# Linear attention: key-value sums held in PSUM on four column strips, turned for the outputs

## The edit

The sums are made with the values (32 columns of `vt`) as weights and the key features (64 columns) as moving data, one matmul for each head, the heads spread over the four strips of 32 output partitions of `psD`. `psD` is set to zero once and every matmul adds to it, so it holds the sums of all tiles so far. ScalarE copies it to `sums` in SBUF after each tile, TensorE turns the two blocks of 128 x 128 of that into `psA`, and VectorE copies the result to `state` with two copies in place of the two additions. The turning stands between the projection of the tile before and the outputs. The last tile makes no sums.

```diff
@@ -1986,6 +1986,7 @@
         vt = sb("vt", [P, 2, H, 32])
         state = sb("state", [P, 2, H, 32])
         oT, rden = sb("oT", [P, 4 * P]), sb("rden", [P, H, 1])
+        sums = sb("sums", [P, 2, 2 * P])
         heads, aT = sb("heads", [P, H, DH]), sb("aT", [P, KC, P])
         wo = sb("wo", [P, KC, D])
         ob, xb = sb("ob", [P, D]), sb("xb", [P, 2, D])
@@ -2026,9 +2027,10 @@
                 link(nc.vector.tensor_tensor(pr[:], pt[:], pp[:, 0, :], ALU.subtract))
                 link(nc.vector.tensor_copy(pp[:, 1, :], pr[:]))
                 link(nc.vector.tensor_tensor(pp[:, 2, :], pr[:], pp[:, 1, :], ALU.subtract))
+                nc.vector.memset(psD[:], 0.0).then_inc(s.made, 1)
                 nc.vector.memset(fw[STACK:STACK + 3, :], -1.0).then_inc(s.made, 1)
 
-        with stage(nc, name, "in0 in1 f_ready f_exp a_ready a_masked d_ready d_added num_ready v_moved o_out "
+        with stage(nc, name, "in0 in1 f_ready f_exp a_ready a_masked d_ready d_out d_turned state_in num_ready v_moved o_out "
                              "turn_ready inverted divided back_ready back_out proj_ready normed based added stats") as (block, s):
             stacks_in = (s.in0, s.in1)
             per_load = 2 * (STACK_LOADS + 16)
@@ -2056,7 +2058,6 @@
                 pe.sem_inc(s.f_exp, 3)
                 pe.sem_inc(s.a_masked, 2)
                 pe.sem_inc(s.num_ready, 2)
-                pe.sem_inc(s.d_added, 2)
                 pe.sem_inc(s.added, 2)
 
                 def features(t, j, u):
@@ -2086,23 +2087,37 @@
                             if n == 3:
                                 last.then_inc(s.a_ready, 1)
 
-                def tile_sums(t, j):
+                def tile_sums(t, j, first):
+                    if not first:
+                        pe.wait_ge(s.d_out, t)
                     pe.wait_ge(s.f_exp, t * 6 + (6 + 3))
-                    pe.wait_ge(s.d_added, t * 2 + 2)
                     pe.wait_ge(s.v_moved, t + 1)
-                    for p in range(PAIRS):
-                        last = nc.tensor.matmul(psD[:, p * 2 * VW:(p + 1) * 2 * VW], kf[:, j % 2, 2 * p:2 * p + 2, :],
-                                                vt[:, j % 2, 2 * p:2 * p + 2, 0:VW], start=True, stop=True)
+                    for b in range(2):
+                        for pair in range(PAIRS):
+                            h, strip, blk = 2 * pair + b, pair % 4, pair // 4
+                            last = nc.tensor.matmul(psD[32 * strip:32 * strip + 32,
+                                                        blk * P + b * MF:blk * P + (b + 1) * MF],
+                                                    vt[:, j % 2, h, :], kf[:, j % 2, h, :],
+                                                    start=False, stop=True, skip_group_check=True)
                     last.then_inc(s.d_ready, 1)
 
-                def outputs(t, j):
+                def state_turned(t, j):
+                    pe.wait_ge(s.d_out, t + 1)
+                    pe.wait_ge(s.a_masked, t * 4 + (4 + 5))
+                    for k in range(2):
+                        last = nc.tensor.transpose(psA[:, 0, k, :], sums[:, j % 2, k * P:(k + 1) * P], m.ident[:])
+                    last.then_inc(s.d_turned, 1)
+
+                def outputs(t, j, first):
                     pe.wait_ge(s.a_masked, t * 4 + 6)
-
+                    pe.wait_ge(s.v_moved, t + 1)
 
                     for h in range(H):
 
                         nc.tensor.matmul(psN[32 * (h % 4):32 * (h % 4) + 32, h // 4, :], vt[:, j % 2, h, :],
                                          a[:, h, :], start=(h < 4), stop=False, skip_group_check=True)
+                    if not first:
+                        pe.wait_ge(s.state_in, 2 * t)
                     for h in range(H):
                         last = nc.tensor.matmul(psN[32 * (h % 4):32 * (h % 4) + 32, h // 4, :],
                                                 state[:, j % 2, h, :], qfT[:, j % 2, h // 2, :],
@@ -2151,12 +2166,14 @@
                     next_features(3)
                     if not first:
                         turned_back(t - 1)
-                    tile_sums(t, j)
+                    if not last:
+                        tile_sums(t, j, first)
                     next_features(4)
                     next_features(5)
                     if not first:
                         projection(t - 1)
-                    outputs(t, j)
+                        state_turned(t - 1, j - 1)
+                    outputs(t, j, first)
 
                 pe.wait_ge(stacks_in[0], per_load)
                 for u in range(6):
@@ -2183,12 +2200,18 @@
                     act.wait_ge(s.back_ready, t + 1)
                     nc.scalar.copy(aT[:].rearrange("p k n -> p (k n)"), psM[:, 0:D]).then_inc(s.back_out, 1)
 
+                def sums_out(t, j):
+                    act.wait_ge(s.d_ready, t + 1)
+                    nc.scalar.copy(sums[:, j % 2, :], psD[:, 0:2 * P]).then_inc(s.d_out, 1)
+
                 def tiles(turn, first):
                     for j in range(BODY):
                         t = turn * BODY + j
                         for u in range(6):
                             if u == 4 and (j >= 2 or not first):
                                 back_out(t - 2)
+                            if u == 4 and (j or not first):
+                                sums_out(t - 1, j - 1)
                             half, kind = u // 3, u % 3
                             act.wait_ge(s.f_ready, t * 6 + (u + 1))
                             if u == 0:
@@ -2254,6 +2277,15 @@
                     nc.vector.tensor_tensor(m.xn[:, t, :], psM[:, D:2 * D], xb[:, j % 2, :], ALU.add)\
                         .then_inc(s.added, 1)
 
+                def state_in(t, j):
+
+                    dve.wait_ge(s.d_turned, t + 1)
+                    for b in range(2):
+                        rows = slice(64 * b, 64 * b + 64)
+                        nc.vector.tensor_copy(state[rows, (j + 1) % 2, b::2, 0:VW],
+                                              psA[rows, 0, 0:2].rearrange("p k (a v) -> p (k a) v", v=32)[:, :, 0:VW])\
+                            .then_inc(s.state_in, 1)
+
                 def turns(turn, first):
                     for j in range(BODY):
                         t = turn * BODY + j
@@ -2266,16 +2298,8 @@
                                     .then_inc(s.a_masked, 1)
                             if half == 0 and (j or not first):
                                 divisors(t - 1, j - 1)
-                        dve.wait_ge(s.d_ready, t + 1)
-
-                        for b in range(2):
-
-                            rows, cols = slice(64 * b, 64 * b + 64), slice(VW * b, VW * b + VW)
-                            nc.vector.tensor_tensor(state[rows, (j + 1) % 2, b::2, 0:VW], state[rows, j % 2, b::2, 0:VW],
-                                                    psD[rows, 0:PAIRS * 2 * VW].rearrange(
-                                                        "p (a b) -> p a b", a=PAIRS)[:, :, cols],
-                                                    ALU.add).then_inc(s.d_added, 1)
                         if j or not first:
+                            state_in(t - 1, j - 1)
                             added(t - 1, j - 1, first and j == 1)
 
                 turns(0, True)
```

## What the kernel has to compute

```python
def step(carry, inp):
    ksum, kv = carry
    q, k, v = inp                      # exp features of queries and keys; values
    ksum = ksum + k
    kv = kv + k[..., :, None] * v[..., None, :]
    num = jnp.einsum('bhmd,bhm->bhd', kv, q)
    den = jnp.einsum('bhm,bhm->bh', q, ksum)
    return ((ksum, kv), (num, den))
...
attn = num / den[..., None]
main = attn @ out_w + out_b
res = main + x
```

## Baseline

| what | value |
|---|---|
| median of 3 runs | 3839.11 us (3817.53 to 3842.03) |
| the profiled execution's own time | 3805.84 us |
| its span in the profile | 3804.1 us |
| TensorE matmul, weight load, busy | 3143.0 us (83%), 2057.8 us (54%) |
| VectorE, ScalarE, GpSimd busy | 2573.2 us (68%), 2013.4 us (53%), 566.0 us (15%) |
| first and last of the sums' matmuls (L2094) | start at 419.3 us and 730.8 us |

### Its profile

The page is one execution under the profiler, slowest core; times in us unless marked ns, Lnnn a source line. Parts: engine busy times, 40 slices in busy tenths (PEclk is TensorE's granted clock), DMA queues, the critical chain, the costliest instruction groups (busy, mean ns, idle before and its releaser), DMA issues. The chain is left out here.

```text
span 3804.1 us, 80199 instructions
## 1 busy us (share of the span) xinstructions
PE 3143.0 (83%) x29414; PEld 2057.8 (54%) x29414; DVE 2573.2 (68%) x4399; ACT 2013.4 (53%) x4179; POOL 566.0 (15%) x591
## 2 busy tenths in 40 slices
PE   3958699729329996869999999999999999718998
PEld 2932588619229996524444444444444444418998
DVE  5656244577665554488878988888888875375654
ACT  3726244218214442207777777777777767504443
POOL 0310011213024332300000000000000000004442
PEclk7979799859659998959999999999999989858999
DMA  6414777345423332420001000100000000204342
GB/s 219 147 61 134 87 81 81 34 139 177 139 70 101 106 87 62 185 71 10 11 14 26 17 18 11 27 19 18 11 18 11 6 10 2 70 20 135 95 106 42
DMA packets 219630, 254.65 MB, mean 67 GB/s; under 512 B 21856, under 2 KB 181600, under 8 KB 219104
## 3 DMA queue, kind: packets, MB, share of 16 engines
q1 hardware_dynamic: 198368, 221.50, 22.4%
q0 software_dynamic: 20992, 29.42, 3.8%
HBM read 171.86 MB, written 78.97 MB: 66 GB/s over the span
## 5 line engine op out<-in xcount | busy, mean ns | idle before, releaser
L1869 DVE TENSOR_REDUCE attn_pmax<-attn_psS 128x2 f32<-128x1024 f32 (+3 forms) x1152 | 1288.6, 1135 | 211.3 <-PE attn_psS L1763 132.3
L1847 ACT ACTIVATE attn_prob<-attn_psS 128x512 f32<-128x512 f32 (+3 forms) x2304 | 1167.1, 562 | 483.1 <-PE attn_psS L1782 362.0
L1807 PE MATMUL attn_psO<-attn_prob,causal_values 128*17 128x256 f32 (+2 forms) x8464 | 676.2, 392 | 15.4 <-ACT attn_oT L1853 15.3
L1757 PE MATMUL attn_psS<-causal_K,causal_Q 50*128 50x512 f32 (+3 forms) x2304 | 582.6, 500 | 60.9 <-DVE attn_pmax L1869 47.2
L1782 PE MATMUL attn_psS<-causal_Q,causal_K 50*128 50x512 f32 (+3 forms) x2304 | 508.5, 432 | 19.7 <-ACT attn_prob L1847 17.9
L1757 PEld LDWEIGHTS attn_psS<-causal_K,causal_Q 50*128 50x128 f32 x2304 | 231.0, 193 | 515.9 <-issue 337.8
L1782 PEld LDWEIGHTS attn_psS<-causal_Q,causal_K 50*128 50x128 f32 x2304 | 242.9, 189 | 108.4 <-ACT attn_prob L1847 59.6
L1723 POOL MEMSET causal_Q<- 2x1024 f32 x64 | 60.5, 945 | 1497.7 <-PE attn_psS L1788 1453.0
L1807 PEld LDWEIGHTS attn_psO<-attn_prob,causal_values 128*17 128x17 f32 x8464 | 141.7, 95 | 253.4 <-issue 121.8
L2264 DVE TENSOR_TENSOR favor_a<-favor_psA,favor_mask 128x512 f32<-128x512 f32 x128 | 82.4, 686 | 132.5 <-PE favor_psA L2084 132.4
L697 PE MATMUL top_b_x_psG<-top_b_x_aTp,top_b_x_w1p 128*128 128x320 f32 x768 | 134.5, 311 | 3.0 <-DVE top_b_x_w1p L901 3.0
(11 more groups left out here) (658 smaller groups left out, 4934.0 us busy)
## 6 DMA issues: line engine op xcount, KB each, us to landing
x_normed<-in_L_ffn_w SPq DMA_DIRECT2D x32, 1024.0 KB, 6.5
qk_pairs<-causal_split_parts SPq DMA_DIRECT2D x32, 512.0 KB, 2.7
tokens<-x_normed SPq DMA_DIRECT2D x12, 1024.0 KB, 10.0
qk_parts<-favor_split_parts SPq DMA_DIRECT2D x32, 384.0 KB, 2.7
favor_qs<-qk_parts SPq DMA_DIRECT2D x96, 128.0 KB
favor_ks<-qk_parts SPq DMA_DIRECT2D x96, 128.0 KB
causal_Q<-qk_pairs SPq DMA_DIRECT2D x192, 64.0 KB, 2.3
causal_K<-qk_pairs SPq DMA_DIRECT2D x192, 64.0 KB, 2.3
```

The lines of the kernel that those rows point to most:

```text
L1757: mm = nc.tensor.matmul(psS[:, banks[b], 0:w], Q[n % QR][stack, p, qt * P:(qt + 1) * P], K[stack, ring, p, 0:w], start=True, stop=c < i, s ...
L1807: mm = nc.tensor.matmul(psO[32 * h:32 * h + DH + 1, q0:q1], V[:, kt, g * G + h, :], prob[:, prob_unit(n, kt) % PR, h, q0:q1], start=first, ...
L1847: nc.scalar.activation(prob[:, k % PR, 2 * p + b, q0:QB], psS[:, banks_of[ev][b], q0:QB], ACT.Exp, scale=DH ** -0.5).then_inc(s.st_done, 1)
L1869: nc.vector.tensor_reduce(pmax[:, n % 2, qt * G + 2 * p:qt * G + 2 * p + 2, c], psS[:, banks_of[ev][0]:banks_of[ev][0] + 2, 0:w], AX.X, AL ...
```

## On the chip

The edit saved 0.74% of the run time.

The changed kernel takes 3804.24 us in the median of 20 runs (3766.2 to 3842.1), the kernel before 3824.54 us over 20 runs of its own. The ratio of after to before is 0.9926, with a 95% interval of 0.99 to 0.9952: faster by 0.74%, or 28 us of 3824.5 (18 to 38). The ratio leaves a few disturbed runs out, so it isn't the quotient of the two medians.

A forecast was written before the change was run, and what follows sets the result against it. The prediction took TensorE to bound the kernel where the change acts. 1.80 - 0.9 - 0.3 - 0.05 = 0.55 us a tile, times 32, saves 18 us; with the median put a little lower still, 3817 us, range 3797 to 3834.

The forecast's parts named there:

- TensorE bounds the tiles, and what leaves it leaves the time: In the linear attention's tiles TensorE is busy 305.21 of 310.00 us; instructions removed from it come off the time.
- The new sums take 0.9 us, bounds 0.5 and 1.0: On TensorE, 32 matmuls with 32-column weights on four strips take 0.9 us a tile in place of 1.80 us.
- The turning costs 0.3 us of TensorE: Two added transposes a tile take 0.3 us of TensorE, after a pair of the same shape at 0.27 us.
- 0.05 us of waiting for the state: State matmuls wait 0.05 us a tile for transposes and two VectorE copies, which just fit behind the masked-product matmuls.
- The copy on ScalarE is free: ScalarE's extra copy of the sums in each tile falls in its idle time; no cost was counted.
- The sum: Saving a tile in the linear attention: 1.80 - 0.9 - 0.3 - 0.05 = 0.55 us, times 32 = 18 us.
- within 1%: The whole kernel's time changes by no more than 1% either way; chance 0.83.
- The median before stood high: Earlier whole-kernel runs scatter over 25 us with their median near the top, so the new median was put a little lower.
- The way to the other side, a floor near 60 ns for each small matmul: Sums on strips take 1.9 us, copies to state come 0.4 us late: +0.8 us a tile with transposes, 3865 us.

## Afterwards

### Why the prediction was right or wrong

The main cause of the measured gain is the new form of the sums of keys times values, with neighbouring matmuls on different strips. On TensorE, which bounds the linear attention, the 16 instructions with 128-column weights took 1.80 us a tile. The 32 with 32-column weights, spread over four strips of output partitions, take 0.59 us. With this form alone, and no accumulation in PSUM, a tile took the same 9.00 us (9.91 before) and the kernel 0.9891 of its former time (0.9836 to 0.9947). With the same matmuls ordered strip after strip the sums took 1.32 us and a tile 9.74 us, and by its time alone the kernel couldn't be told from the one before (0.9979, interval 0.9942 to 1.0015).

One instruction of the new form holds its strip for 56 ns, and one of the old form took 112 ns. So 32 of the new in a single line would be 1.79 us, as long as 16 of the old: the whole gain of the new form is that the strips run side by side.

The runs' times agree once the granted clock is allowed for. One slope of time against mean granted clock, fitted through 43 runs of four kernels with a level for each, leaves a scatter of 2.0 us. At a clock of 0.89 the levels are 3829.5 us before, 3830.3 with the accumulation alone, 3820.8 strip after strip, and 3797.3 with the strips and no accumulation (4 runs). These are estimates; the largest difference comes out 2 or 3 us too large, as a shorter stage at full clock also lowers the mean clock.

Point by point:

- **TensorE bounds the tiles, and what leaves it leaves the time: right.** Its time a tile, from one copy of a tile's outputs on ScalarE to the next, fell by 0.91 us, and 31 steps of that are 28 us, the 0.74% measured (28 us, 18 to 38).
- **The new sums take 0.9 us, bounds 0.5 and 1.0: this is the step that failed in size.** They take 0.59 us, and start 0.09 us later behind the transposes ahead of them. The prediction leaned on the state matmuls, 31 ns each with 128 moving columns, and took it that the weight loads might keep the price there with 64. They don't: the sums' matmuls come at 0.59 us / 32 = 18 ns each. In the trace four start within 20 ns, one for each strip by the program's order, and the next four 56 ns later (80 ns in the first round). The state matmuls have the same weights and twice the columns, and their fours start 109 ns apart: half the columns is half the time. The Trainium skill, page "TensorE: Matmul & The Clock Gate", section "Part 3: Packing small matmuls — row/col tiling", has matmuls in separate tiles of the array start about 4 ns apart and run together; the trace agrees in kind, with 6 or 7 ns.
- **The turning costs 0.3 us of TensorE: nearly right.** It costs 0.21 us. With the transposes and copies left out a tile fell from 9.00 to 8.78 us. Part of the turning lies where TensorE loaded no weights before: that pause ahead of the outputs was 0.33 us, and is 0.17 us behind the transposes.
- **0.05 us of waiting for the state: none came.** The outputs took 1.89 us before and after, and also with the copies and the wait for them left out. The two copies (0.63 us) end 0.16 us before the state matmuls start.
- **The copy on ScalarE is free: right.** It takes 0.37 us, from 578.46 us on. The next exponential starts at 578.77 us, 0.45 us behind the first of the matmuls whose results it reads (578.32 us); before, that was 0.46 us (573.33 and 572.87).
- **The sum** was 1.80 - 0.9 - 0.3 - 0.05 = 0.55 us a tile, 18 us in all. With the measured terms it is 1.80 - 0.59 - 0.09 - 0.21 = 0.91 us, 28 us. Of the 0.36 us missed, the new sums are 0.22, the turning 0.09 and the waiting 0.05, all to the same side. The direction, "within 1%" and the range (3797 to 3834 us, measured 3804.24) held, while the gain was half as large again as the sum said.
- **The median before stood high: right in direction, too small in size.** The forecast took 4 us off for it, but over 20 runs that median is 3824.54 us and not 3839.11. The forecast of 3817 us is 12.8 us above the measured median, most of it from this; the range was wide enough for both misses.
- **The way to the other side, a floor near 60 ns for each small matmul: it doesn't apply.** The state matmuls, at 31 ns each, already lay below it. A strip is held for 56 ns by an instruction with 64 columns, which is near that figure, but four strips are held at once.

The Trainium skill, page "TensorEngine Tiling (Array Packing)", section "Performance Considerations", advises swapping the two operands and tiling the columns where the moving side is narrow. The trace agrees: the moving side was 34 columns, and the swap with the heads spread over the strips made the sums three times as fast (1.80 to 0.59 us).

Part of the change brought nothing. Keeping the sums in PSUM over all tiles, put alone into the old form, left a tile at 9.90 us and the kernel at 0.9984 (0.9943 to 1.0025). VectorE was busy for 151.63 of 310.00 us before, and its addition lay on no path that TensorE waited for: from 425 to 705 us TensorE's matmuls waited for 1.0 us in all, for the masks. Adding per tile on VectorE after the turning is as fast as keeping them.

### What to carry to other kernels

Where one side of a small matmul has at most 32 columns, try it as the weights, with neighbouring instructions on different strips: the order alone was worth 0.74 of the 0.91 us a tile here. Price it as rounds of four, each as long as one instruction holds its strip (here 56 ns for 64 fp32 columns, 109 ns for 128), and not from the time per instruction at another number of columns. The eight rounds here are 0.45 of the 0.59 us; the rest lies at the two ends. A pair of 128 x 128 transposes that brings the result back the right way cost about 0.2 us here, so the swap pays where it saves clearly more than that.

### What the runs showed of the hardware

- TensorE overlaps groups of matmuls on different column strips even where the program orders them strip after strip: 32 instructions of 56 ns in one line would be 1.79 us, and they took 1.32. Each strip's first started 253 ns after the first of the strip before, though eight of 56 ns take 448.
- Matmuls with 34 moving columns and a new block of 128-column weights each started 112 ns apart, as their weight loads did, where the first two of a tile started 31 ns apart. That the loads set the 112 ns is read from this; no run changed the width of the weights alone.
- Most of the scatter between runs goes with the granted TensorE clock. Among the changed kernel's 20 runs it falls from 0.900 at the shortest, 3766.2 us, to 0.877 at the longest, 3842.1 us. The clock goes with the difference of the two profiled spans too, which is 17.6 us only (3804.1 and 3786.5), though GpSimd's additions of the normalization behind the linear attention start 26.8 us earlier after the change (719.5 and 746.3 us). The later attention, which the change doesn't touch, took 1574.0 us before and 1584.3 us after (first to last start of its L1757 matmuls), and 1626.1 us in the trace of the accumulation alone. In this order:

```profile
1625.70:3199.80 1574.10, 1494.81 (x14711) 658.99 (x14711) 1330.32 (x1341) 1110.20 (x2190) 53.43 (x57) 0.94 0.07 18
1598.80:3183.10 1584.30, 1505.45 (x14709) 659.85 (x14709) 1330.31 (x1341) 1110.16 (x2190) 53.37 (x57) 0.93 0.06 17
1627.50:3253.70 1626.20, 1548.56 (x14711) 671.35 (x14711) 1332.06 (x1341) 1110.02 (x2190) 53.54 (x57) 0.90 0.06 17
```

  The work is the same, and VectorE's and ScalarE's busy times hardly move; the time is longer where the clock is lower. In such a case the tile's length, from a row that comes once a tile, shows an effect of 0.1 us that the whole time can't.
- Early in the stage TensorE once stood still for 1.84 us in the middle of the masked products after the change, and for 3.37 us with the turning left out, though nothing that the profile shows held it. Behind the longer one the clock fell to the lower of its two levels (0.53 granted from 476.9 to 480.5 us, where 1.00 is full), and a tile took 10.18 us in place of 8.78; behind the shorter one it stayed at 1.00. The other traces have no gap of that size at that place. Packets of the instruction queues were under way around both gaps, but around the same place in the traces without a gap too. No run looked for the cause, and it stays open.
